# A three-stage attention and expert kernel as one program without stage borders, with the last stage's sums reordered and its normalisation on GpSimd

## Chip, cores and metric

The kernel runs on one core of one Trainium2 chip. The metric is the device time of one execution in microseconds (us). Engines: PE is TensorE, DVE is VectorE, ACT is ScalarE, POOL is GpSimd, SP is SyncE, which here only issues DMAs.

## What is computed

The input is 16 sequences of 512 tokens of width 128, all fp32. Cut to what matters:

```
x   = layernorm(x + proj(softmax(q k^T / sqrt(128)) v))       # per sequence
a   = layernorm(x) * nw + nb                                   # gate input
mask, rank = top-1 of a @ wg; rank = tokens before it with the same expert (capacity 1024)
moe = gelu(a @ inter_w[e] + b) @ output_w[e] + ob[e]           # 8 experts, inner width 512
res = gelu(a @ res_inter_w + b) @ res_output_w + b
out = layernorm(x + res * coef0 + moe * gate * coef1 + x)      # coef = softmax(a @ res_coef)
```

The last line adds x twice, once as the residual inside the block and once around it. The kernel keeps x normalised in `rows` and a per-token factor in `coef_all[..., 3]` with which that residual is weighed.

## The kernel before

**Three stages**, each a `with nc.Block()` of its own with its own buffers (`c1`, `c2`, `c3`). At the end of a block every engine waits at a barrier until all five have arrived.

Stage 1 (lines 207 to 850) does attention and the gate for 16 sequences, software-pipelined: step i does scores and softmax of sequence i, values and output projection of i-1, the normalised rows of i-2, gate and ranks of i-3. Each engine runs its list in program order; semaphores with counts tie the engines together. On PE a step is `scores`, `values` of three of four blocks, `rank`, the fourth `values` block, `project` (for i+1), `turn_xn`, `out_proj`, `turn_probs`, `logits`, `turn_probs`. `rank` waits for `maskb`, which DVE makes at the end of `gate` (L730). On DVE a step is two `row_max`, `norm_bias`, two `row_max`, `gate`, `slots_and_coefs`, `row_sums`, `z_low`, `slot_coef`, `x_norm`. On ACT it is `exps`, `gate_exp`, `normalise`, `x_high`, `o_copy`, `z_high`, `xnT_copy`, `probT_copy`. POOL does `factors` (powers, L817 and L819), `x_bias` (L810), `x_low` (L804) and `scatter` (L201), four indirect DMAs per sequence that put each token's row into its expert's slot in `slots_dram`. The last steps (i = 16, 17, 18) drain the pipeline and already start the residual network of sequences 0 and 1: `res_up` (L155 to L157), `res_gelu` (L162), `res_down` (L170 and L176), `res_keep`. SP ends the stage by waiting for all scatters and loading the first two slot tiles.

Stage 2 (lines 853 to 1107) runs 16 tiles of 512 slots through the 8 experts: `turn` (L914), `up`, `down`, `back` (L943) on PE, `e_copy` (L986) on ACT, and on POOL `give_back` (L1037), four indirect DMAs per tile into `moe_dram`. Its last steps contain `res_up` of sequence 2 and the preparation (`res_high`, `res_low`) of sequence 3.

Stage 3 (lines 1110 to 1277): PE does `res_up` and `res_down` of the remaining sequences, a step being 12 + 1 + 16 matmul calls, with the result of sequence b in PSUM bank 4 + b % 4. SP loads `moe` of a sequence only after all `give_back` DMAs are in. ACT's `weigh` makes y0 = moe * coef2 (L1164); DVE's `total` makes y1 = res * coef0 + y0 (L1211), y2 = rows * coef3 + y1 (L1216), the statistics (L1222, `moments` L44 to L50) and the variance (L1228); POOL's `factor` takes the power (L1191); DVE's `norm` (L1235) writes `res`, SP stores it. So nothing of `total` can run before the expert results are back. `res_down` of sequence b waits until the y1 of sequence b-4 has been read out of its bank.

Of the kernel before, what the change touches and what calls it, by code (L numbers as in the profile page):

```python
# [5 lines left out]
F32 = mybir.dt.float32  # L6
F32R = mybir.dt.float32r
# [6 lines left out]
P = 128  # L14
# [4 lines left out]
def build(nc, x_tok, x_T, w_attn, b_proj, small, inter_w, output_w, res_w, res_out_w, res_out_b, consts, tokens,  # L19
# [32 lines left out]
    with ExitStack() as ctx:  # L52
# [30 lines left out]
        zero_t = sb("zero_t", [P, I])  # L83
        empty_t = sb("empty_t", [P, J, RW])
# [42 lines left out]
        out2_done = sem("out2_done")  # L127
        r_kept = sem("r_kept")
        y1_ready = sem("y1_ready")
# [50 lines left out]

        def res_keep(act, b):
            act.wait_ge(out2_done, b + 1)
            act.activation(r_early[:, b], psum[4 + b][:], ACT.Copy).then_inc(r_kept, 1)
# [23 lines left out]
        with ExitStack() as c1:  # L207
            def sb1(name, shape, dt=F32):
                return c1.enter_context(nc.sbuf_tensor(name, shape, dt))

            def sem1(name):
                return c1.enter_context(nc.semaphore(name))

            bias_raw = sb1("bias_raw", [2, D])
            bias_hi = sb1("bias_hi", [2, D], F32R)
            bias_lo = sb1("bias_lo", [2, D])
            bias_sum = sb1("bias_sum", [2, D])
            w_raw = sb1("w_raw", [P, 4, D])
            a_f = sb1("a_f", [P, D])
            res_raw = sb1("res_raw", [P, I])  # L220
            xt_in = sb1("xt_in", [P, 2, T])
            x_in = sb1("x_in", [P, 2, J, D])
            xtH = sb1("xtH", [P, 2, T], F32R)
            xtL = sb1("xtL", [P, 2, T], F32R)
            xb = sb1("xb", [P, 2, J, D])
            zH = sb1("zH", [P, 2, T], F32R)
            zL = sb1("zL", [P, 2, T], F32R)
            nmax = sb1("nmax", [P, 2, J])
            rsum = sb1("rsum", [P, 2, J])
            rinv = sb1("rinv", [P, J])  # L230
            prob = sb1("prob", [P, J, T])
            probT = sb1("probT", [P, 2, J, T])
            oT = sb1("oT", [P, T])
            r1 = sb1("r1", [P, 2, J, D])
            stats = sb1("stats", [P, J, 6])
            mom = sb1("mom", [P, J, 3])
            var = sb1("var", [P, J])
            vq = sb1("vq", [P, 2, 3, J])
            rs = sb1("rs", [P, 2, 3, J])
            nb = sb1("nb", [P, 2, J])  # L240
# [1080 lines left out]
```

## Time and profile before

| | us |
|---|---|
| median of 3 runs | 462.2 (459.74 to 465.09) |
| the profiled execution | 461.49 |
| its span, first to last instruction | 459.7 |
| busy in the span: PE, DVE, ACT, POOL | 407.0, 350.2, 305.0, 238.2 |
| first PE instruction of stage 2 | at 233.59 |
| first PE instruction of stage 3 | at 357.46 |

The profile is of one execution. Times in rows are us from the start of the span. An idle time in square brackets stands before the instruction, with what ended it. Matmuls are pipelined: the time between two starts says more than the length of one.

### The profile page before, as it was taken

What the parts mean: (1) busy time and instruction counts of PE and PEld (TensorE: products, weight loads), DVE (VectorE), ACT (ScalarE), POOL (GpSimd) and SP (SyncE); (2) the same over time, 40 slices, a digit from 0 to 9 for tenths busy, and PEclk for the clock granted to TensorE, in tenths of its full rate; (3) what the DMA queues carried; (4) which work ended last, traced back from release to release, by engine and by line L of the source; (5) the groups of instructions that cost most, each with busy time, mean ns of one, the idle gap of its engine ahead of it and who ended that gap; (6) DMA issues with size and microseconds to landing.
All of it is one profiled execution on the core that took longest, in us unless ns stands there. A gap on an engine that the chain in (4) does not pass through costs nothing. (4 is left out here: it accounts for less than half of the span.)

```text
span 459.7 us, 8177 instructions
## 1 busy us (share of the span) xinstructions
PE 407.0 (89%) x2362; PEld 325.1 (71%) x2362; DVE 350.2 (76%) x1205; ACT 305.0 (66%) x614; POOL 238.2 (52%) x236
## 2 busy tenths in 40 slices
PE   5799999999999999987759999999980899999991
PEld 3567777676666666756548888888760898999991
DVE  4666888888888887763249999999930099998787
ACT  2568777778777777765447887778760476666660
POOL 4325777777777777776400666666664022221111
PEclk9899999999999999998979999999996799999997
DMA  5743244441211111200043134322110223222111
GB/s 178 256 176 107 71 162 159 158 154 57 60 55 51 29 30 55 73 9 5 10 140 95 31 101 129 116 72 70 41 34 6 93 76 109 93 91 93 56 63 67
DMA packets 26514, 39.42 MB, mean 86 GB/s; under 512 B 4656, under 2 KB 9905, under 8 KB 26470
## 3 DMA queue, kind: packets, MB, share of 16 engines
q1 hardware_dynamic: 21412, 34.35, 23.2%
q0 software_dynamic: 4096, 4.08, 2.9%
q10 hardware_dynamic: 962, 0.47, 0.4%
q8 instruction: 19, 0.31, 0.3%
q14 instruction: 25, 0.20, 0.1%
HBM read 22.10 MB, written 21.23 MB: 94 GB/s over the span
## 5 line engine op out<-in xcount | busy, mean ns | idle before, releaser
L1037 POOL DMA_INDIRECT moe_dram<-e_out,s_in x64 | 66.6, 1040 | 57.2 <-ACT e_out L986 42.2
L201 POOL DMA_INDIRECT slots_dram<-rows,slot_all x64 | 63.8, 996 | 29.7 <-issue 16.6
L176 PEld LDWEIGHTS bank<-res_out,h 128*128 128x128 f32 x512 | 68.3, 198 | 6.2 <-ACT h L162 1.3
L176 PE MATMUL bank<-res_out,h 128*128 128x128 f32 x512 | 69.3, 282 | 0.3
L162 ACT ACTIVATE h<-bank,vecs 128x512 f32<-128x512 f32 x64 | 43.3, 684 | 33.0 <-PE bank L157 33.0
L1191 POOL TENSOR_TENSOR rs<-ve,expo 128x4 f32<-128x4 f32 x16 | 18.7, 1169 | 85.5 <-DVE ve L1228 85.5
L389 PE MATMUL bank<-probT,x_in 128*128 128x512 f32 x128 | 61.0, 601 | 0.8 <-issue 0.8
L520 ACT ACTIVATE prob<-bank,nmax 128x512 f32<-128x512 f32 x64 | 43.7, 686 | 25.3 <-DVE nmax L621 25.2
L975 ACT ACTIVATE h<-bank,vecs 128x512 f32<-128x512 f32 x64 | 44.1, 689 | 15.4 <-PE bank L926 8.3
L621 DVE TENSOR_REDUCE nmax<-bank 128x1 f32<-128x512 f32 x64 | 42.6, 686 | 5.7 <-PE bank L380 5.6
L1079 DVE TENSOR_TENSOR hL<-h,hH 128x512 fp32r<-128x512 f32 x64 | 45.2, 707 | 2.2
L546 ACT ACTIVATE probT<-bank 128x512 f32<-128x512 f32 x64 | 34.8, 595 | 16.8 <-PE bank L430 16.8
L155 PE MATMUL bank<-xH,resH 128*128 128x512 f32 x64 | 30.6, 478 | 13.9 <-PEq L897 13.2
L804 POOL TENSOR_TENSOR xtL<-xt_in,xtH 128x512 fp32r<-128x512 f32 x16 | 20.5, 1283 | 32.9 <-ACT xtH L507 32.9
L389 PEld LDWEIGHTS bank<-probT,x_in 128*128 128x128 f32 x128 | 23.0, 189 | 18.5 <-issue 17.3
L430 PE MATMUL bank<-cst,prob 128*128 128x128 f32 x256 | 34.7, 280 | 0.9 <-ACT probT L546 0.9
L430 PEld LDWEIGHTS bank<-cst,prob 128*128 128x128 f32 x256 | 30.3, 149 | 1.8 <-issue 1.7
L1077 DVE CAST hH<-h 128x512 fp32r<-128x512 f32 x64 | 29.4, 460 | 1.0 <-ACT h L975 1.0
L148 DVE TENSOR_TENSOR xL<-kept_T,xH 128x512 fp32r<-128x512 f32 x16 | 11.0, 690 | 24.7 <-ACT xH L143 24.7
L378 PE MATMUL bank<-xtH,zH 128*128 128x512 f32 x64 | 27.2, 425 | 1.8 <-DVE zL L615 1.8
L924 PE MATMUL bank<-sH,wiH 128*128 128x512 f32 x64 | 28.1, 439 | 0.0
L526 ACT ACTIVATE rows<-r,nb,rs 128x128 f32<-128x128 f32 x64 | 26.2, 484 | 1.3 <-DVE nb L628 1.3
(152 smaller groups left out, 1042.6 us busy)
## 6 DMA issues: line engine op xcount, KB each, us to landing
slots_dram<-empty_t SPq DMA_DIRECT2D x4, 1056.0 KB, 6.7
s_in<-slots_dram SPq DMA_DIRECT2D x16, 264.0 KB, 2.7
xt_in<-x_T SPq DMA_DIRECT2D x16, 256.0 KB
x_in<-x_tok SPq DMA_DIRECT2D x16, 256.0 KB, 2.6
moe_dram<-zero_t SPq DMA_DIRECT2D x4, 1024.0 KB, 5.3
moe<-moe_dram SPq DMA_DIRECT2D x16, 256.0 KB, 2.9
out<-res SPq DMA_DIRECT2D x16, 256.0 KB, 2.0
wi_in<-inter_w SPq DMA_DIRECT2D x8, 256.0 KB, 3.1
```

The lines of the kernel that those rows point to most:

```text
L155: pe.matmul(psum[c][:], resH[:, q], xH[:, u], start=True, stop=False)
L162: act.activation(h2[:, u, c], psum[c][:], ACT.Gelu_apprx_tanh, bias=res_bias[:, c:c + 1])\
L176: mm = pe.matmul(R, h2[:, u, c, j * P:(j + 1) * P], res_out[:, c], start=False, stop=(c == IC - 1), skip_group_check=True)
L201: po.indirect_dma_start(out=slots_dram, out_offset=bass.IndirectOffsetOnAxis(ap=slot_all[:, b, j:j + 1], axis=0), in_=rows[:, b, j], in_of ...
L389: mm = pe.matmul(psum[6][:], x_in[:, u, k], probT[:, u, k], start=(k == 0), stop=(k == J - 1))
L430: mm = pe.transpose(psum[4 + j % 2][:, k * P:(k + 1) * P], prob[:, j, k * P:(k + 1) * P], ident)
L520: act.activation(prob[:, j], psum[j][:], ACT.Exp, bias=nmax[:, u, j:j + 1], accum_out=rsum[:, u, j:j + 1]).then_inc(prob_ready, 1)
L546: act.activation(probT[:, u, :, j * P:(j + 1) * P], psum[4 + j % 2][:].rearrange("p (k q) -> p k q", k=J), ACT.Copy)\
L621: ve.tensor_reduce(nmax[:, u, j:j + 1], psum[j][:], AX.X, ALU.max, negate=True)\
L975: act.activation(h[:, c], psum[c][:], ACT.Gelu_apprx_tanh, bias=e_bcol[:, e, c:c + 1]).then_inc(h_ready, 1)
L1037: po.indirect_dma_start(out=moe_dram, out_offset=bass.IndirectOffsetOnAxis(ap=s_in[:, t % RING, j, D:D + 1].bitcast(U32), axis=0), in_=e_o ...
L1079: ve.tensor_tensor(hL[:, u, c], h[:, c], hH[:, u, c].bitcast(F32), ALU.subtract)\
```

## The change

**One program.** The three blocks become three functions `attention()`, `experts()`, `residual()`, each of which returns its five engine functions; one `nc.Block()` at the end calls them one after the other on every engine. There is no barrier between stages. Three `with ExitStack()` groups place the large buffers so that those of later stages lie on those of earlier ones. `residual`'s buffers start behind a pad of 6144 elements, on `hH` and `hL` of the experts. Three waits are new: `r_kept` before the first `turn` on PE, `moe_zeroed` on ACT before the first expert weights, and `e_ready` of all 16 tiles on PE at step 6 of the last stage.

**Order in stage 1.** On PE `rank` moves behind all four `values` blocks and `project`, and at step 17 behind `res_down` of sequence 0; `out_proj` moves ahead of `turn_xn`. On DVE the four `row_max` stand together, and the sums of the gate (`gate_sums`) move ahead of the wait for the ranks.

**Last stage.** ACT's `weigh` now scales `rows` by coef3, which needs no expert result. DVE's `first` adds the residual network's output (y1, now four buffers), its `second` adds the expert rows straight from the loaded `moe`, followed by the statistics. `second` lags: `ended(b)` says how many sequences have had it by step b (0 before step 4, then 1, 2, 4, 5, 7, 8, 9, ...). For sequence 15 the order is reversed: expert rows first, then the residual network's output, block by block out of four banks (`last_down`). The normalisation (`norm`) moves from DVE to POOL.

```diff
-                            values(i - 1, v, range(J - 1))
-                        if real(i - 3):
-                            rank(i - 3, v)
-                        if real(i - 1):
-                            values(i - 1, v, (J - 1,))
+                        values(i - 1, v, range(J))
...
+                    if real(i - 3):
+                        rank(i - 3, v)
+                    if real(i - 1):
+                        out_proj(i - 1, v)
...
-            with nc.Block() as block:
-                @block.tensor
-                def _(pe):
+            def tensor(pe):
                     def step(b, u, k):
+                    if b == 6:
+                        pe.wait_ge(e_ready, NT)
                         for c in range(IC):
                                 res_up(pe, b, u, c)
-                            if late(b - 1):
+                        if b == NB:
+                            last_down(pe, b - 1, 1 - u, c)
+                        elif late(b - 1):
                                 res_down(pe, b - 1, 1 - u, (k - 1) % 4, c)
...
-                            act.activation(y0[:, u, j], moe[:, k, j], ACT.Copy, scale=coef_all[:, b, j, 2:3])\
+                        act.activation(y0[:, u, j], rows[:, b, j, 0:D], ACT.Copy, scale=coef_all[:, b, j, 3:4])\
...
+                def norm(b, u):
+                    po.wait_ge(mean2_ready, b + 1)
+                    po.wait_ge(rs2_ready, b + 1)
+                    wait(po, stored[u], (b // 2) * 16)
+                    for j in range(J):
+                        po.tensor_scalar(res[:, u, j], y2[:, u, j], mean2[:, u, j:j + 1], rs2[:, u, j:j + 1],
+                                         ALU.subtract, ALU.mult).then_inc(res_ready, 1)
...
+                def second(b, u, k):
+                    ve.wait_ge(moe_loaded[k], (b // 4 + 1) * 16)
+                    wait(ve, res_ready, J * (b - 1))
+                    for j in range(J):
+                        ve.wait_ge(y1_ready, J * b + j + 1)
+                        ve.scalar_tensor_tensor(y2[:, u, j], moe[:, k, j], coef_all[:, b, j, 2:3], y1[:, k, j],
+                                                ALU.mult, ALU.add).then_inc(y2_ready, 1)
+                    end(b, u)
...
                     def step(b, u, k):
...
+                    if late(b + 1) and b > EARLY + 1:
+                        res_low(ve, b + 1, 1 - u)
+                    if b <= NB:
+                        first(b - 2, (k - 2) % 4)
+                    if b == NB:
+                        last_first(NB - 1, 1 - u, (k - 1) % 4)
+                    for q in range(ended(b - 1), ended(b)):
+                        if q < NB - 1:
+                            second(q, q % 2, q % 4)
+                        else:
+                            last_second(q, q % 2, q % 4)
```

PE in a middle step of stage 1 before, from the end of the scores to the ranks:

```order
L380 MATMUL bank<-xtL,zH 128x512
L389 MATMUL bank<-probT,x_in 128x512 [waits r1_ready,probT_ready,x_loaded1]
L389 MATMUL bank<-probT,x_in 128x512 x2
L399 MATMUL bank<-maskb,upper_b 128x32 [waits gate_step,mask_ready]
L401 MATMUL bank<-tsum,ones_b 128x32
```

And the same place in the changed kernel:

```order
L363 MATMUL bank<-xtL,zH 128x512
L372 MATMUL bank<-probT,x_in 128x512 [waits r1_ready,probT_ready,x_loaded0]
L372 MATMUL bank<-probT,x_in 128x512 x3
L397 MATMUL bank<-xtH,aH 128x512 [waits prob_ready,xtL_ready]
L398 MATMUL bank<-xtH,aL 128x512
L399 MATMUL bank<-xtL,aH 128x512
L382 MATMUL bank<-maskb,upper_b 128x32 [waits gate_step,mask_ready]
L384 MATMUL bank<-tsum,ones_b 128x32
```

The first rank matmul (L399 before, L382 now) has moved behind one more values block and the three matmuls of `project`.

PE at step 17 of stage 1 before, where the ranks of sequence 14 (their last three rows are shown) stand ahead of the first `res_down` (L170, L176), and `turn_xn` of sequence 15 (L422) behind it:

```order
L404 MATMUL bank<-maskb,ident_b 128x24
L404 MATMUL bank<-maskb,ident_b 128x16
L404 MATMUL bank<-maskb,ident_b 128x8
L170 MATMUL bank<-bias_pair,ones_pair 128x512 [waits probT_ready,prep_w,res_loaded]
L176 MATMUL bank<-res_out,h 128x128 [waits h2_ready] x4
L176 MATMUL bank<-res_out,h 128x128 x12
L422 MATMUL bank<-cst,rows 128x128 [waits slot_step,xn_ready]
```

The same place now, from the last `res_up` of sequence 0 to the start of the ranks (L382):

```order
L158 MATMUL bank<-xL,resH 128x512
L171 MATMUL bank<-bias_pair,ones_pair 128x512 [waits probT_ready,prep_w,res_loaded]
L177 MATMUL bank<-res_out,h 128x128 [waits h2_ready] x4
L177 MATMUL bank<-res_out,h 128x128 x12
L382 MATMUL bank<-maskb,upper_b 128x32 [waits gate_step,mask_ready]
```

`res_down` of sequence 0 now runs before PE waits for the mask, so `turn_xn` follows the ranks at once.

DVE at the start of the last stage now, from the last `res_low` of the expert stage (L149) to the first `second` (L1170):

```order
L149 TENSOR_TENSOR xL<-kept_T,xH 128x512 [waits in2_done,xH_ready]
L1162 SCALAR_TENSOR_TENSOR y<-r_early,coef_all,y 128x128 [waits y0_ready,r_kept]
L1162 SCALAR_TENSOR_TENSOR y<-r_early,coef_all,y 128x128 x3
L1162 SCALAR_TENSOR_TENSOR y<-r_early,coef_all,y 128x128 [waits y0_ready,r_kept]
L1162 SCALAR_TENSOR_TENSOR y<-r_early,coef_all,y 128x128 x3
L149 TENSOR_TENSOR xL<-kept_T,xH 128x512 [waits in2_done,xH_ready] x2
L1162 SCALAR_TENSOR_TENSOR y<-bank,coef_all,y 128x128 [waits y0_ready,out2_done]
L1162 SCALAR_TENSOR_TENSOR y<-bank,coef_all,y 128x128 x3
L1170 SCALAR_TENSOR_TENSOR y<-moe,coef_all,y 128x128 [waits y1_ready,moe_loaded0]
```

Before, the same engine had at this place:

```order
L148 TENSOR_TENSOR xL<-kept_T,xH 128x512 [waits in2_done,xH_ready]
L897 UNCONDITIONAL_BRANCH
L1200 UNCONDITIONAL_BRANCH [waits barrier_Pool_Activation_PE_DVE_SP_release]
L148 TENSOR_TENSOR xL<-kept_T,xH 128x512 [waits in2_done,xH_ready]
L1211 SCALAR_TENSOR_TENSOR y<-r_early,coef_all,y 128x128 [waits y0_ready]
L1211 SCALAR_TENSOR_TENSOR y<-r_early,coef_all,y 128x128 x3
L1216 SCALAR_TENSOR_TENSOR y<-rows,coef_all,y 128x128 [waits y1_ready] x4
```

The barrier is gone, three `first` (sequences 0 to 2) and the preparation (`xL`) of sequences 4 and 5 now stand ahead of the first instruction that needs an expert row.

## Rows read from the trace of the kernel before

**Rows 1.** The page: PE's busy tenths in 40 slices of 11.5 us.

```profile
PE   5799999999999999987759999999980899999991
```

**Rows 2.** Who waited for whom, whole run: total us, times, longest us.

```profile
PE bank L155 <- PEq L897: 13.2, 1, 13.2
PE bank L399 <- DVE maskb L730: 10.6, 13, 3.0
PE bank L914 <- PEq L314: 6.2, 1, 6.2
```

**Rows 3.** Timeline of PE, one middle step of stage 1: start, us, what [idle before].

```profile
125.64 0.48 PE L378 MATMUL bank<-xtH,zH 128*128 128x512 f32 x1
...
128.48 2.74 PE L389 MATMUL bank<-probT,x_in 128*128 128x512 f32 x6
131.81 0.19 PE L399 MATMUL bank<-maskb,upper_b 128*128 128x32 bf16 x1 [0.59 <-DVE maskb L730]
...
137.59 0.48 PE L378 MATMUL bank<-xtH,zH 128*128 128x512 f32 x1
```

**Rows 4.** Timelines of DVE, POOL and ACT in the same step.

```profile
130.80 0.95 DVE L730 TENSOR_TENSOR maskb<-cst,cm 128x32 bf16<-128x32 f32 x1
...
133.23 1.21 DVE L658 TENSOR_TENSOR cg<-coef_all,grec 128x4 f32<-128x4 f32 x1
...
130.43 1.27 POOL L810 TENSOR_TENSOR xb<-x_in,b_vp 128x512 f32<-128x512 f32 x1
133.13 1.29 POOL L804 TENSOR_TENSOR xtL<-xt_in,xtH 128x512 fp32r<-128x512 f32 x1 [1.43 <-ACT xtH L507]
...
133.24 0.60 ACT L537 ACTIVATE oT<-bank 128x512 f32<-128x512 f32 x1 [0.19 <-PE bank L389]
```

**Rows 5.** Timelines of PE and ACT at step 17, the end of stage 1.

```profile
211.26 0.19 PE L399 MATMUL bank<-maskb,upper_b 128*128 128x32 bf16 x1 [3.02 <-DVE maskb L730]
...
211.88 5.34 PE L176 MATMUL bank<-res_out,h 128*128 128x128 f32 x32
217.06 0.60 PE L422 MATMUL bank<-cst,rows 128*128 128x128 f32 x4
...
213.19 0.24 ACT L532 ACTIVATE gex<-lgd 128x40 f32<-128x40 f32 x1
```

**Rows 6.** Timeline of POOL: the last indirect DMA before each border.

```profile
227.03 0.97 POOL L201 DMA_INDIRECT slots_dram<-rows,slot_all  x1 [0.30 <-issue]
...
350.77 0.97 POOL L1037 DMA_INDIRECT moe_dram<-e_out,s_in  x1 [0.30 <-issue]
```

**Rows 7.** First slot loads on SP's queue; landing times of s_in (225:245), then moe (352:372).

```profile
229.20 0.80 SPq L195 DMA_DIRECT2D s_in<-slots_dram  x2
...
DMA to landing us min/median/max: 2.7/2.9/3.0
...
DMA to landing us min/median/max: 2.6/3.3/4.3
```

**Rows 8.** PE at stage 3's border, two stretches with all engines, PE's last matmuls.

```profile
343.65 0.66 PE L943 MATMUL bank<-cst,eT 128*128 128x128 f32 x4 [0.78 <-ACT eT L981]
...
357.40:366.15 8.75, 8.69 (x46) 7.85 (x46) 0.69 (x1) 3.19 (x6) 0.00 (x0) 0.74 0.38 123
366.15:446.33 80.18, 79.39 (x544) 72.28 (x542) 71.75 (x316) 54.60 (x121) 16.62 (x14) 1.00 0.25 80
...
446.65 3.73 PE L176 MATMUL bank<-res_out,h 128*128 128x128 f32 x32
```

Columns of the stretches: length, busy PE, PE weight load, DVE, ACT, POOL, granted clock, DMA share, GB/s.

**Rows 9.** POOL by line; DVE's last instructions of the run.

```profile
L1191 POOL TENSOR_TENSOR rs<-ve,expo 128x4 f32<-128x4 f32 x16 | 18.7, 1169 | 85.5 <-DVE ve L1228 85.5
L798 POOL COPY bv_b<-vecs 128x128 f32<-128x128 f32 x1 | 0.3, 287 | 1.8 <-DMA bproj_row<-b_proj 1.8
...
456.04 1.12 DVE L1235 TENSOR_SCALAR res<-y,mean,rs 128x128 f32<-128x128 f32 x4 [0.19 <-issue]
```

**Rows 10.** DVE in the last stage by line: count, busy us, mean ns (366.15:446.33).

```profile
L1235 DVE TENSOR_SCALAR res<-y,mean,rs 128x128 f32<-128x128 f32 x53 | 14.8, 342 | 0.2 <-issue 0.2
```

More of the change, by code:

```diff
@@ L82, in build @@
         b_vp = sb("b_vp", [P, D])
-        zero_t = sb("zero_t", [P, I])
-        empty_t = sb("empty_t", [P, J, RW])
         tok_t = sb("tok_t", [P, NB * J], U32)
@@ L179, in res_down, with last_down @@
                 mm.then_inc(out2_done, 1)
+        def last_down(pe, b, u, j):
+            if j == 0:
+                pe.wait_ge(h2_ready, IC * (b + 1))
+            R = psum[j][:, 0:D]
+            pe.matmul(R, ones_pair[:], bias_pair[:, j], start=True, stop=False, skip_group_check=True)
+            for c in range(IC):
+                mm = pe.matmul(R, h2[:, u, c, j * P:(j + 1) * P], res_out[:, c], start=False,
+                               stop=(c == IC - 1), skip_group_check=True)
+            mm.then_inc(last_done, 1)
         def res_keep(act, b):
@@ new lines, in gpsimd, with give_back, step @@
+            def gpsimd(po):
+                def give_back(t, u):
+                    po.wait_ge(e_ready, t + 1)
+                    for j in range(J):
+                        po.indirect_dma_start(
+                            out=moe_dram,
+                            out_offset=bass.IndirectOffsetOnAxis(
+                                ap=s_in[:, t % RING, j, D:D + 1].bitcast(U32), axis=0),
+                            in_=e_out[:, u, j], in_offset=None, bounds_check=S - 1,
+                            oob_is_err=False).then_inc(e_stored[u], 16)
+                po.wait_ge(moe_zeroed, 64)
+                def step(t, e, k):
+                    if real(t - 2):
+                        give_back(t - 2, k % 2)
+                schedule(po, step)
@@ new lines, in tensor, with step @@
+            def tensor(pe):
+                def step(b, u, k):
+                    if b == 6:
+                        pe.wait_ge(e_ready, NT)
+                    for c in range(IC):
+                        if late(b, EARLY + 1):
+                            res_up(pe, b, u, c)
+                        if b == NB:
+                            last_down(pe, b - 1, 1 - u, c)
+                        elif late(b - 1):
+                            res_down(pe, b - 1, 1 - u, (k - 1) % 4, c)
+                for b in range(EARLY + 1, NB + 1):
+                    step(b, b % 2, b % 4)
@@ new lines, in scalar, with weigh, step @@
+            def scalar(act):
+                def weigh(b, u):
+                    wait(act, y1_ready, J * (b - 1))
+                    for j in range(J):
+                        act.activation(y0[:, u, j], rows[:, b, j, 0:D], ACT.Copy, scale=coef_all[:, b, j, 3:4])\
+                            .then_inc(y0_ready, 1)
+                def step(b, u, k):
+                    for c in range(IC):
+                        if late(b):
+                            res_gelu(act, b, u, c)
+                        if c == 1:
+                            weigh(b - 1, 1 - u)
+                    if late(b + 2):
+                        res_high(act, b + 2, u)
+                act.wait_ge(s_ready, NB)
+                for b in range(EARLY):
+                    weigh(b, b)
+                res_high(act, EARLY + 2, EARLY % 2)
+                for b in range(EARLY + 1, NB + 1):
+                    step(b, b % 2, b % 4)
```

1747 lines of the change are left out of this document (854 added, 893 removed).

## The prediction

> **What bounds the kernel now.** I read the page first for where PE stands still: its busy digits are 9 or close to it in most slices, 7 to 8 around slice 19, 5 in slice 21 and 0 in slice 31 [rows 1]. PE is the bound in all three stages, so what matters is where it waits and what ends the wait. The list of waits names three places [rows 2]: 13.2 us once ahead of the last stage, 6.2 us once ahead of the expert stage, and 10.6 us in 13 pieces for `maskb` in stage 1. The first two are ended by PE's own sequencer, which is the barrier.
>
> How long a barrier costs is read from what came before it. POOL's last indirect DMA ends at 228.0 at the first border and at 351.74 at the second [rows 6]. The first PE instructions behind them start at 233.59 and 357.46, 5.6 and 5.7 us later: the barrier follows POOL, whatever PE has to do. But the data that POOL sent is there earlier: the slot loads, which wait for the scatters to land and stand ahead of the barrier, are issued at 229.20 [rows 7], 1.2 us after POOL.
>
> Then the step of stage 1 on PE's timeline [rows 3]: from 125.64 to 137.59 it takes 11.95 us, and the only hole is 0.59 us for `maskb`. In the last stage PE is busy 79.39 of 80.18 us [rows 8], DVE 71.75.
>
> **The change part by part**, against the profiled execution of 461.49 us (span 459.7 and 1.8 around it).
>
> *Stage 1, middle steps.* `rank` moves from behind three values blocks to behind four and `project`. Three blocks take 2.74 us [rows 3], so one takes 0.91; with `project` (three matmuls) the ranks come over 1.5 us later in the order, and the hole of 0.59 is covered. It occurs in 13 steps, which would give 7.6 us. What is late next is `out_proj`, now directly behind `rank`: it waits for oT, which ACT can copy only once the values are done and `x_high` is off its list. Before, oT is made from 133.24 to 133.84 [rows 4], 7.6 to 8.2 us into the step. Now the values are done 0.3 us earlier (0.59 less of hole, 0.28 less for the ranks inside them), the `row_max` stand together and ACT is done some 0.6 us sooner, so oT is ready about 7.4 to 7.6 us into the step; PE reaches `out_proj` at 2.84 + 4 x 0.91 + 0.75 + 0.28 = 7.5. So nothing or 0.1 to 0.2 us of new wait. The DVE chain behind the ranks (slots, z_low, x_norm) ends about 12.4 us into the step, 1.0 after the next step begins, where `row_max` can start at 1.0: no slack is left there. I take 0.40 us a step, 13 x 0.40 = 5.2 us; the ends are 0 and 7.6.
>
> Two DVE instructions in this step take 0.95 and 1.21 us [rows 4]; both end when a POOL instruction that runs beside them ends (xb at 131.70, xtL at 134.42). The Trainium skill, page "SBUF — State Buffer", section "Who interferes with whom", says that a VectorE instruction with two SBUF inputs and a GpSimd instruction reading SBUF lock each other out for a whole instruction; the trace agrees with it, with these two rows. For stage 1 this is inside the bounds above: `maskb` comes some 0.6 us earlier, before xb starts.
>
> *End of stage 1.* PE waits 3.02 us for the mask of sequence 14 and only then starts `res_down`, which takes 5.34 us instead of 3.7 because it starts cold, and `turn_xn` of sequence 15 follows at 217.06 [rows 5]. With `res_down` first, from 208.2, it is over at 212.7; the ranks follow, and the slots of sequence 14 wait for gex, which is there at 213.43 [rows 5]. So `turn_xn` starts at about 214.15, 2.9 us earlier, and with it logits, mask, slots and scatter of sequence 15, the chain that sets the first border. POOL's scatter of 14 does not move (it waits for gex either way) and is over at 220, ahead of 15's. I take 2.9; the ends are 0 and 3.6.
>
> *First border.* PE now waits for the first slot tile: 229.20 + 2.9 [rows 7] = 232.1 instead of 233.59: 1.5 us. The expert weights are split before that. `r_kept`, which is new ahead of it, comes over 5 us earlier and costs nothing. Ends: 1.2 and 1.7.
>
> *Second border.* PE's last instruction of the expert stage starts at 343.65 [rows 8]; 0.45 us later, at 344.1, it can begin `res_up` of sequence 3, whose inputs are ready (xL at 342). That is 13.3 us before 357.46. It stays warm: the first step took 8.75 us at a granted clock of 0.74, later ones (80.18 / 12) 6.68 at 1.00 [rows 8]: 2.1 us. What must be there: ACT copies the last tile until 344.9, then weighs sequences 0 and 1 (1.2 us each) and makes xH of 4, so the gelus of 3 begin at 347.9 and end at 351.7, where `res_down` of 3 needs them at about 351.6. I give 0.3 us for that, and get back 0.8 that the stretch before spent waiting [rows 8]. The end of PE's work then moves from 450.4 (446.65 + 3.73) by 13.3 + 2.1 + 0.8 - 0.3 = 15.9 us.
>
> Whether this holds rests on DVE, which is in order. Its first `second` waits for expert rows. POOL ends at 351.74, the loads go out 1.2 later and land after 2.6 to 4.3 [rows 7]: 356 to 357.3. Ahead of it stand the xL of 4 and 5, so PE can go on through step 5, until 344.1 + 3 x 6.6 = 363.9. The xL of 6 follows `second` of 0 (2.9 us): 359.6 to 361. Cover left: 3 to 4 us. Then DVE has to catch up. Its work per sequence is 71.75 / 14 = 5.1 us (14 powers by POOL in the stretch [rows 8]); `norm` leaves it, 14.8 / 53 x 4 = 1.1 us [rows 10], so 4.0 stay, against 6.6 of PE. A step with two `second` has 4.0 + 2.9 = 6.9, with one 4.0. DVE ends the catch-up without PE waiting.
>
> POOL takes the normalisation: per sequence one power, 1.17 us, and four 128x128 instructions that the trace has on POOL only as a COPY, 0.29 us, or as a whole power, 1.17 us [rows 9]. So between 2.3 and 5.8 us per sequence, under 6.6 in both cases. I take 0.35, near the COPY, which has the same shape. The Trainium skill, "GPSIMD Engine Reference", section "Elementwise — side-by-side cycle accounting", gives at best 1.8 cycles per element at 1.2 GHz; as an estimate that is 0.19 us for 128 elements and its dispatch, so the sum would be the same.
>
> *The tail.* Before, PE ends at 450.4 and the span 9.3 us later: DVE is a sequence behind, its last `norm` starts at 456.04 [rows 9]. Now DVE has done `first` of 14 and half of 15 while PE works; behind PE's end T come the rest of `second` of 14 (1.2), the last sum, statistics and moments of 15 (2.8), the power 1.1, four norms 1.4, the store 2.5: T + 9.0. I take 0.3 us of gain; with norms at 1.17 it would be a loss of 3.0.
>
> *Memory placement and the other new waits* cost nothing: the experts' `hH` and `hL` have been read before `back` of the last tile, and step 6 comes long after the last copy of experts' output.
>
> Sum: 5.2 + 2.9 + 1.5 + 15.9 + 0.3 = 25.8; 461.49 - 25.8 = 435.7. The runs' median is 0.7 above the profiled execution: 436.
>
> **The rivals.**
>
> *The mask's wait is replaced by another in stage 1.* For it: no slack at `row_max`, and oT within 0.1 us. Against it: PE's own work is 11.36 us a step and every engine else is below. Then 5.2 falls away: 441.
>
> *The last stage pays a wait per step.* In-order ACT has `weigh` between the gelus, DVE lags. Half a microsecond in each of 13 steps is 6.5: 442.5. Against it: 0.8 us was lost in the whole stretch before, with DVE fuller than now.
>
> *The kernel gets slower: norm on POOL locks DVE out in the last stage.* DVE's `second` reads two SBUF tensors, and rows 4 show such instructions standing until POOL's ends. Of each norm instruction's length p all could fall on DVE: 4.0 + 4p per sequence. DVE starts on the expert rows at 356 - 9.6 = 346.4 and has 16 sequences, less 4.6 us done ahead, and 5.5 us of power, norms and store behind: it reaches the old span of 459.7 at 4.0 + 4p = 7.1, p = 0.77. At p = 1.17, the power's row, the time would be 346.4 + 16 x 8.7 - 4.6 + 5.5 + 1.8 = 488. At p = 0.35 it is 5.4 a sequence, under 6.6, and nothing happens. The section on interference named above makes such blocking the rule; as a mechanism it decides only above the p given.
>
> *The change doesn't do what it says*: if the barrier's time were the landing of POOL's DMAs, it would stay as a wait of DVE. The slot loads issued 1.2 us behind POOL speak against it, and PE would have cover until 363.9 anyway.
>
> **How the numbers follow.** Forecast 436 with its own range of 432 to 439.5: 0.68. Stage 1 without gain, 441: 0.18. Waits in the last stage, 442.5: 0.09. POOL locking DVE, 488: 0.03. Otherwise, near no change: 0.02. The range for 8 in 10 reaches down to 430.5 (all 7.6 us of stage 1, more at its end and in the last stage) and up to 444 (both smaller rivals, and most of their sum). A change of 1% is about what the measurement of this kernel can tell from none: faster by over 1% 0.95, within 1% 0.02, slower 0.03.
>
> **What would show each step right or wrong.** In the profile after: steps of stage 1 at 11.5 us with no wait at the ranks, or with one at `out_proj` or the scores instead; `turn_xn` of 15 within 3 us behind the first `res_down`; the first `turn` at the landing of s_in; no PE hole over 1 us between the last `back` and the end, and a clock of 1.0 there; POOL's norm at 0.3 to 0.5 us; DVE's xL of 6 ahead of PE's step 6. The prediction is wrong if PE waits for xL in the last stage, if norm takes more than 0.77 us, or if the step of stage 1 stays at 11.9.

## The result and the profile after

The changed kernel takes 445.7 us (median of 4 runs, 444.90 to 447.51) where the kernel before, run beside it, takes 462.1; the ratio of the two is 0.965, interval 0.958 to 0.971. Six more runs of it (e0 below) give the same: 445.6 against 462.6. It is 16 to 17 us faster, not the 26 forecast, and outside the predicted range. The profiled execution took 447.51, its span 445.7, so in this pair of profiles 14.0 us of span are to be explained against 25.8.

The page after, the span and the rows that answer to [rows 1]:

```profile
span 445.7 us, 8153 instructions
...
PE   4799999999999999988939999999999999999960
...
PEclk9799999999999999999969999999999999999995
```

The zero of slice 31 (counted from 1) is gone, and from slice 22 to 38 PE is busy 90% or more, at 0.90 or more of the full clock. But the last slice is now 0, and the one ahead of it 6: PE ends there, and other work follows.

The list of PE's waits (total us, times, longest us), where [rows 2] had two barriers and `maskb`:

```profile
PE bank L874 <- DMA s_in<-slots_dram: 5.7, 1, 5.7
PE bank L348 <- DMA bproj_row<-b_proj: 3.8, 1, 3.8
PE bank L420 <- ACT oT L517: 2.4, 5, 1.3
```

The same middle step of stage 1 as in [rows 3], on PE, with the DVE, ACT and ranks rows that answer to [rows 4]:

```profile
126.55 0.47 PE L361 MATMUL bank<-xtH,zH 128*128 128x512 f32 x1
...
129.40 3.59 PE L372 MATMUL bank<-probT,x_in 128*128 128x512 f32 x8
...
133.53 0.19 PE L382 MATMUL bank<-maskb,upper_b 128*128 128x32 bf16 x1
...
133.91 1.16 PE L420 MATMUL bank<-w_vp,oT 128*128 128x128 f32 x8
134.90 0.60 PE L405 MATMUL bank<-cst,rows 128*128 128x128 f32 x4
...
138.12 0.48 PE L361 MATMUL bank<-xtH,zH 128*128 128x512 f32 x1
...
131.46 0.19 DVE L711 TENSOR_TENSOR maskb<-cst,cm 128x32 bf16<-128x32 f32 x1
...
133.28 0.57 ACT L517 ACTIVATE oT<-bank 128x512 f32<-128x512 f32 x1
```

The step takes 11.57 us. `maskb` is ready 1.9 us ahead of the ranks and takes 0.19 us instead of 0.95; oT (L517) is ready at 133.85, just in time for `out_proj` (L420) at 133.91. There is no hole.

End of stage 1 and first border, on PE, POOL and SP, answering to [rows 5 to 7]:

```profile
202.06 1.16 PE L420 MATMUL bank<-w_vp,oT 128*128 128x128 f32 x8 [1.25 <-ACT oT L517]
...
204.52 1.06 PE L427 MATMUL bank<-vecs,kept_T 128*128 128x10 f32 x8 [0.87 <-ACT kept_T L521]
...
208.30 0.39 PE L171 MATMUL bank<-bias_pair,ones_pair 128*128 128x512 f32 x1
...
213.04 0.63 PE L405 MATMUL bank<-cst,rows 128*128 128x128 f32 x4 [0.38 <-DVE lsel L624]
...
223.50 0.97 POOL L212 DMA_INDIRECT slots_dram<-rows,slot_all  x1 [0.30 <-issue]
...
225.68 0.81 SPq L206 DMA_DIRECT2D s_in<-slots_dram  x2
...
229.07 1.09 PE L874 MATMUL bank<-cst,s_in 128*128 128x128 f32 x4 [5.73 <-DMA s_in<-slots_dram]
```

The first two rows are step 16, where the new order makes PE wait; more on them below.

Second border, and the stretch behind it (columns as in [rows 8]):

```profile
339.69 0.66 PE L903 MATMUL bank<-cst,eT 128*128 128x128 f32 x4 [0.78 <-ACT eT L941]
...
340.10 0.48 PE L156 MATMUL bank<-xH,resH 128*128 128x512 f32 x1
...
347.58 0.97 POOL L997 DMA_INDIRECT moe_dram<-e_out,s_in  x1 [0.30 <-issue]
...
353.56 1.14 DVE L1170 SCALAR_TENSOR_TENSOR y<-moe,coef_all,y 128x128 f32<-128x128 f32 x4 [3.98 <-DMA moe<-moe_dram]
...
340.00:353.00 13.00, 13.00 (x91) 11.84 (x89) 4.61 (x14) 10.74 (x27) 6.73 (x7) 1.00 0.13 30
353.00:428.00 75.00, 75.00 (x519) 68.61 (x518) 59.15 (x257) 48.52 (x103) 65.07 (x70) 1.00 0.31 99
```

PE goes on 0.41 us behind the first `back` matmul of the last tile. DVE waits 4.0 us for the expert rows, and PE does not notice: 88 us without a hole.

The tail, on PE, DVE and POOL, and POOL's norm by line:

```profile
429.13 1.11 PE L188 MATMUL bank<-res_out,h 128*128 128x128 f32 x8
...
433.66 0.17 DVE L1202 TENSOR_SCALAR ve<-var 128x4 f32<-128x4 f32 x1
...
432.38 3.14 POOL L1144 TENSOR_SCALAR res<-y,mean,rs 128x128 f32<-128x128 f32 x4 [0.17 <-issue]
435.49 1.02 POOL L1137 TENSOR_TENSOR rs<-ve,expo 128x4 f32<-128x4 f32 x1
436.68 3.12 POOL L1144 TENSOR_SCALAR res<-y,mean,rs 128x128 f32<-128x128 f32 x4 [0.17 <-issue]
...
L1144 POOL TENSOR_SCALAR res<-y,mean,rs 128x128 f32<-128x128 f32 x64 | 56.6, 895 | 2.7 <-issue 2.3 <-POOL rs L1137 0.4
```

PE ends at T = 429.13 + 1.11 = 430.24 and the span at 445.7: 15.5 us, where it was 9.3. The variance of sequence 15 is ready at 433.83, but POOL normalises sequence 14 until 435.49 and only then takes the power. The last norm ends at 439.80, and the span 5.9 us later, although the store lands 2.0 us after its issue.

Position by position, in both profiles, with the prediction's term beside:

| from | to | gained there, us | predicted |
|---|---|---|---|
| start | scores of step 15 (185.31, now 184.28) | 1.0 | 5.2 |
| there | `turn_xn` of 15 (217.06, now 213.04) | 3.0 | 2.9 |
| there | first `turn` (233.59, now 229.07) | 0.5 | 1.5 |
| there | last `back` (343.65, now 339.69) | -0.6 | 0 |
| there | PE's end (450.38, now 430.24) | 16.2 | 15.9 |
| there | end of the span | -6.2 | 0.3 |

The sum is 14.0. Two places are wrong: the middle steps of stage 1 and the tail.

The first row also holds 1.7 us of low clock in the profile after, which e0 below deals with. The profile of e2, whose edit is in the tail alone, has the same first two steps as the kernel before. Down to PE's end it gives, row by row, 2.6, 3.0, 1.2, -0.2 and 16.2 us. With the tail's -6.2 that is 16.6, close to the medians' 16.4.

### The profile page after: what moved, and what is told of

The parts are those of the page before. It is cut to its first block and busy times, and to the rows that moved or that the text cites. A ratio compares the mean times of both kernels' runs of the same rounds, so it can differ in the third digit from the quotient of the medians.

```text
span 445.7 us, 8153 instructions
## 1 busy us (share of the span) xinstructions
PE 408.9 (92%) x2365; PEld 326.0 (73%) x2365; DVE 323.3 (73%) x1141; ACT 302.2 (68%) x614; POOL 291.8 (65%) x300
## 5 line engine op out<-in xcount | busy, mean ns | idle before, releaser
L177 PEld LDWEIGHTS bank<-res_out,h 128*128 128x128 f32 x480 | 62.1, 191 | 6.1 <-ACT h L163 1.3
L177 PE MATMUL bank<-res_out,h 128*128 128x128 f32 x480 | 63.2, 276 | 0.3
L1144 POOL TENSOR_SCALAR res<-y,mean,rs 128x128 f32<-128x128 f32 x64 | 56.6, 895 | 2.7 <-issue 2.3
L372 PE MATMUL bank<-probT,x_in 128*128 128x512 f32 x128 | 57.6, 593 | 0.8 <-issue 0.8
L935 ACT ACTIVATE h<-bank,vecs 128x512 f32<-128x512 f32 x64 | 44.0, 688 | 15.9 <-PE bank L886 11.4
L600 DVE TENSOR_REDUCE nmax<-bank 128x1 f32<-128x512 f32 x64 | 43.8, 691 | 8.0 <-PE bank L363 8.0
L372 PEld LDWEIGHTS bank<-probT,x_in 128*128 128x128 f32 x128 | 24.1, 189 | 25.2 <-issue 24.0
L1137 POOL TENSOR_TENSOR rs<-ve,expo 128x4 f32<-128x4 f32 x16 | 17.1, 1069 | 15.1 <-DVE ve L1202 15.1
L798 POOL TENSOR_TENSOR rs<-vq,expo 128x8 f32<-128x8 f32 x16 | 26.2, 1637 | 0.0
```

Source lines behind the costliest of these rows:

```text
L177: mm = pe.matmul(R, h2[:, u, c, j * P:(j + 1) * P], res_out[:, c], start=False, stop=(c == IC - 1), skip_group_check=True)
L372: mm = pe.matmul(psum[6][:], x_in[:, u, k], probT[:, u, k], start=(k == 0), stop=(k == J - 1))
L600: ve.tensor_reduce(nmax[:, u, j:j + 1], psum[j][:], AX.X, ALU.max, negate=True)\
L935: act.activation(h[:, c], psum[c][:], ACT.Gelu_apprx_tanh, bias=e_bcol[:, e, c:c + 1]).then_inc(h_ready, 1)
L1144: po.tensor_scalar(res[:, u, j], y2[:, u, j], mean2[:, u, j:j + 1], rs2[:, u, j:j + 1], ALU.subtract, ALU.mult).then_inc(res_ready, 1)
```

## The experiments

The kernel before, measured beside them, has medians of 462.5 to 463.0. Times are medians; "T" is the end of PE's last matmuls in that run's profile. In rows, PEld is PE's weight load, and PEq, POOLq and SPq are an engine's instruction queue.

**The changed kernel again (e0, no edit).**

> The changed kernel itself again, for a second profile. Question: steps 0 and 1 of stage 1 took 12.0 and 11.4 us instead of 11.3 and 10.4, with a granted clock of 0.50 between 20 and 24 us. Theory A: this is the chance of one execution; the second profile has step 1 starting at about 21.4 and the clock near 0.9 there, and the time is 445.7 or up to 1.7 less. Theory B: the changed program starts cold by its own making; step 1 starts at 22.1 again. The tail (15.5 us from the start of PE's last step end to the end of the span) should recur within 0.3 us in either case.

445.57 us (444.24 to 447.14). Its profile starts step 1 at 22.18 again, with a clock of 0.50. That looked like theory B, but the next run decided for A: in its profile the same program text at this place ran at full clock. The clock's stretches, first of the changed kernel, then of the next experiment (columns as in [rows 8]):

```profile
20.00:22.00 2.00, 1.45 (x7) 1.48 (x8) 0.71 (x1) 1.22 (x3) 1.92 (x2) 0.50 0.16 29
22.00:24.00 2.00, 2.00 (x8) 1.61 (x7) 0.19 (x1) 0.87 (x2) 0.00 (x0) 0.50 0.30 102
```

```profile
20.00:22.00 2.00, 1.44 (x11) 1.31 (x12) 0.71 (x1) 1.68 (x4) 1.94 (x2) 1.00 0.09 15
22.00:24.00 2.00, 2.00 (x10) 1.65 (x9) 1.58 (x3) 1.18 (x4) 0.00 (x0) 1.00 0.37 116
```

In the first PE runs at 1.2 GHz, in the second at 2.4. Step 2 begins at 33.51 there and at 31.82 here: 1.7 us. PE was busy 7.7 of the 10 us ahead of it in the first, at a granted clock of 0.87, and 7.0 in the second, at 1.00. Of the 13 profiles of this study, five have the slow steps 0 and 1 (12.0 and 11.4 to 11.5 us instead of 11.3 and 10.4), with the old order of stage 1 (e3) among them as well as the new. It is a matter of the execution, and the pair that the table compares happened to have it on one side only.

**DVE normalises the last two sequences (e2).**

> Edit: only the last two sequences (14 and 15) are normalised on DVE, behind the variance of 15. Theory A (the tail is lost by POOL: norm of 14 delays factor of 15 by 1.7 us, norm of 15 takes 3.1 instead of 1.1, and the span ends 5.9 us after POOL's last norm where the store alone needs 2.5): DVE's last norm ends at T + 6, the span at T + 8.5 against T + 15.5, so 7.0 us less than the changed kernel, about 438.7. Theory B (the end follows POOL's last instruction, now the power of 15 at T + 4.7, by 5.9 us): 4.9 us less, 440.8. Theory C (the 3.4 us behind the last store are there whatever the engine): 3.6 us less, 442.1.

```diff
                 for b in range(NB):
                     factor(b, b % 2)
-                    norm(b, b % 2)
+                    if b < NB - 2:
+                        norm(b, b % 2)
```

with `norm(14)` and `norm(15)` as DVE's last work. 440.17 us, 5.4 less than the changed kernel. POOL's and DVE's last instructions of its timeline:

```profile
431.27 1.09 POOL L1137 TENSOR_TENSOR rs<-ve,expo 128x4 f32<-128x4 f32 x1 [1.70 <-DVE ve L1212]
...
432.56 1.12 DVE L1181 TENSOR_SCALAR res<-y,mean,rs 128x128 f32<-128x128 f32 x4 [0.25 <-POOL rs L1137]
```

DVE is done at 433.68, the store lands at about 435.7, and the span ends at 438.2. That is 5.8 us behind POOL's power (432.36): theory B, T + 10.7. Theory A fails by 2 us.

The trace also shows what stands in between. At the end of the block POOL's queue has a DRAIN instruction (its line, count, shortest/median/longest ns, first and last start), first in e2, then in e5 below:

```profile
L1302 POOLq DRAIN  x1: 6767/6767/6767, 431.2 to 431.2; - x1
```

```profile
L1332 POOLq DRAIN  x1: 3122/3122/3122, 451.0 to 451.0; - x1
```

In e2 it ends at 438.0, 5.65 us behind POOL's power, and the other engines are released 0.2 us later. In e5 it ends at 454.16, 0.07 behind POOL's last instruction.

**POOL works last (e6).**

> Edit: as the kernel with DVE's norm for the last two sequences, and POOL writes one small memset once the last store has landed, which changes no output. Theory B (the end of the program comes about 5.9 us after POOL's last instruction): POOL is done some 3.5 us later than in e2 (at 435.9 instead of 432.4 on its profile's clock), so the time is 3.5 us longer than e2, 443.7. Theory C (what follows the last store is the same whatever POOL does): within 0.3 us of e2's 440.2.

```diff
+                po.wait_ge(stored[1], 16 * NB // 2)
+                po.memset(rs2[:, 0], 0.0)
```

444.45 us, 4.3 more than without the memset; theory B gave 3.5. Its last row, with a span of 442.7:

```profile
436.72 0.10 POOL L1152 MEMSET rs<- 128x4 f32 x1 [3.41 <-DMA out<-res]
```

From its end to the end of the span are 5.9 us, the third time. Theory C is out: what ends the program follows POOL, whatever POOL's last instruction is.

**Three blocks again (e5).**

> Edit: the changed kernel with the same functions, buffers and order, but in three blocks again, so with both barriers. At the first border PE starts 5.6 us behind POOL's last scatter (1.0 us later than now), at the second 5.6 us behind POOL's last indirect DMA, 14.1 us later than now, and starts cold (2.1 us): 17.2 us in all, which is what the prediction's terms say of the barriers. Theory A (the 5.9 us between POOL's last instruction and the end of the span belong to a block in which POOL has issued indirect DMAs, and the third block has none): the tail gets back 3.4 us, and the time is 445.6 + 17.2 - 3.4 = 459.4. Theory B (they come behind any last work of POOL): 462.8. Rival: part of the 17.2 us is caught up by DVE being less behind, under 458.

```diff
         with nc.Block() as block:
             @block.sync
             def _(sp):
                 attend_sync(sp)
...
+        with nc.Block() as block:
+            @block.sync
+            def _(sp):
                 expert_sync(sp)
```

459.21 us, theory A to 0.2 us. PE's waits, and POOL's last norm, with a span of 456.6:

```profile
PE bank L156 <- PEq L1311: 13.2, 1, 13.2
PE bank L874 <- PEq L1290: 6.9, 1, 6.9
...
450.97 3.12 POOL L1144 TENSOR_SCALAR res<-y,mean,rs 128x128 f32<-128x128 f32 x4 [0.17 <-issue]
```

From the last `back` to T are 106.2 us, in the changed kernel 90.5: the second barrier costs 15.6 (predicted 15.9). From `turn_xn` of 15 to the first `turn` are 17.2 us instead of 16.0: 1.1 for the first. This is a low reading: in eight of the ten profiles without barriers the stretch takes 15.3 to 15.6 us, which makes it 1.6 to 1.9. And here, with the same norm on POOL, the span ends 2.5 us behind it (454.09), with the store. So the 5.9 us belong to the end of a block in which POOL has issued indirect DMAs. The blocks of [rows 6] were such blocks: their DRAINs end 5.3 us behind POOL's last instruction, and PE started 5.6 to 5.7 us behind it. The third block of the kernel before was not, and its DRAIN ends 0.08 us behind POOL. All 16 ends of blocks with such DMAs in the 13 profiles show 5.3 to 5.65 us, the three without show 0.1. No run varied the number or kind of POOL's DMAs, so that they are the reason is inferred from this sorting. One program moved this cost to the end of the run.

**Nothing of POOL's in the tail (e7).**

> Edit: as e2, and the powers of the last two sequences are not POOL's either: ACT takes the square root of the variance (its table is loaded ahead, by a root of something else whose result is not used), DVE the reciprocal, then norm. POOL's last instruction is the norm of sequence 13, 2 us before PE ends. Theory B (the end followed POOL): the span ends with the store, norm of 15 at T + 6.2, end at T + 8.7 to 9, 1.7 to 2.0 us less than e2: 438.3. Theory C (4.5 us always pass between the last norm and the end): 440.2 less at most 0.3. If ACT's table is loaded in the tail after all, 1.3 us come on top.

```diff
+                    act.activation(root[:, b % 2], ve2[:, b % 2], ACT.Sqrt).then_inc(root_ready, 1)
...
+                    ve.reciprocal(rs2[:, b % 2], root[:, b % 2]).then_inc(rs2_ready, 1)
+                    norm(b, b % 2)
```

439.09 us: 1.1 less than the run with POOL's powers. In its profile, with a span of 437.5, DVE's last norm is

```profile
433.93 1.11 DVE L1188 TENSOR_SCALAR res<-y,mean,rs 128x128 f32<-128x128 f32 x4 [0.21 <-DVE rs L1242]
```

and the span ends 2.5 us behind it, T + 8.9. POOL's DRAIN is still 5.65 us behind its last norm, but it is over at 431.86 and nobody waits for it. The tail is as short as before (9.3). It was expected to gain 1.7 to 2.0, and the profile's tail did (10.7 to 8.9); the medians show 1.1.

**All norms on DVE (e1).**

> Edit: norm of all 16 sequences goes back to DVE (1.1 us each, one sequence behind the sums), POOL keeps only the power. Theory A (POOL's norm only cost in the tail; DVE has room for 5.1 us per sequence against 6.6 of PE, and PE does not wait while DVE catches up): the same as e2, 440.2. Theory B (DVE cannot catch up: 82 us of work from 349 on, where PE ends at 430): PE waits for xL or for a bank, or the tail starts late, 1 to 4 us more than e2: 441 to 444. Theory C (POOL's norm with its two SBUF inputs held DVE back in the middle): 1 us less than e2.

```diff
                         if q < NB - 1:
                             second(q, q % 2, q % 4)
                         else:
                             last_second(q, q % 2, q % 4)
+                        if q > 0:
+                            norm(q - 1, (q - 1) % 2)
```

441.61 us, 1.4 more than e2, so theory A is not met. PE waits nowhere in the last stage, though DVE is busy 32.1 of 33 us between 362 and 395. Of theory B the milder part holds, "the tail starts late": the tail is 11.7 us against e2's 10.7, because DVE's norm of 14 (431.09, 1.11 us) now stands ahead of the last sum of 15. POOL's power of 15 ends at 436.17, and the span 5.9 us behind it. So all of `norm` on POOL costs 4.0 us against all of it on DVE, and POOL's norm for the first 14 sequences buys about 1. Theory C falls with two rows, DVE's `second` in the changed kernel and here:

```profile
L1170 DVE SCALAR_TENSOR_TENSOR y<-moe,coef_all,y 128x128 f32<-128x128 f32 x60 | 17.1, 345 | 6.4 <-DMA moe<-moe_dram 4.0 <-POOL res L1144 2.4
```

```profile
L1161 DVE SCALAR_TENSOR_TENSOR y<-moe,coef_all,y 128x128 f32<-128x128 f32 x60 | 17.0, 345 | 4.1 <-DMA moe<-moe_dram 3.9
```

345 ns with POOL's norm beside it and 345 without. Of the 60 in the changed kernel, 17 begin while a norm of POOL is running; 14 of these take 348 ns or less, the longest 453.

**Stage 1's order undone (e3).**

> Edit: the order of the middle steps of stage 1 on PE and DVE is put back (ranks ahead of the last values block, turn_xn ahead of out_proj, row_max in two pairs, the gate's sums behind the ranks); step 17 keeps res_down ahead of the ranks. As predicted the order is worth 5.2 us: 450.9. By the steps of the two traces it is worth 0.37 us in each of 13 steps less 0.55 in two early ones, 3.7 us: 449.4, and the early cold clock is not of its making. If the order also makes the early cold clock, or gives nothing otherwise, it is worth about 1.0: 446.7.

```diff
                     if real(i - 1):
-                        values(i - 1, v, range(J))
+                        values(i - 1, v, range(J - 1))
+                    if real(i - 3) and i != NB + 1:
+                        rank(i - 3, v)
+                    if real(i - 1):
+                        values(i - 1, v, (J - 1,))
...
                     if real(i):
-                        for j in range(J):
-                            row_max(i, u, j)
+                        row_max(i, u, 0)
+                        row_max(i, u, 1)
```

and so on as before. 448.33 us: by the medians the order of the middle steps is worth 2.8, less than either 5.2 or 3.7 and more than 1.0. Its steps from 5 on take 11.93, the changed kernel's 11.57 (one of them 11.83); step 4 takes 12.22 against 11.94; its steps 2 and 3 take 10.79 and 11.16, the changed kernel's 11.32 and 11.76. Both profiles have the slow first steps, and step 14 starts at 175.24 against 172.82: 2.4 us, and 2.9 at step 15 (187.16 against 184.28). The new order gives some of this back where the pipeline drains. From the scores of step 15 to the first `res_up` of sequence 0, this run and the kernel before take 19.9 us, the changed kernel 21.2: PE waits 1.25 us for oT and 0.87 for `kept_T` in step 16 (the rows at 202.06 and 204.52 above). PE's end is at 431.16 here, 430.24 in the changed kernel and 429.85 in its second profile. So profiles with the same slow start show about 1 us at PE's end where the medians show 2.8. Executions with and without the slow first steps are mixed in the medians, and their shares are not known.

**turn_xn first (e4).**

> Edit: in the changed order only the swap of out_proj and turn_xn is undone (turn_xn first). Theory A: the 0.55 us that steps 2 and 3 lost come from turn_xn standing behind out_proj, so that kept_T and the logits come late; steps 2 and 3 are back at 10.8 and 11.2 us, the steady step stays at 11.56: 1.1 us less, 444.6. Theory B: out_proj in front is what lets DVE's chain begin earlier; without it the steady step goes back towards 11.9: up to 4 us more, 449.7. Theory C: no difference (within 0.3 us), the early steps are limited by something else.

```diff
-                    if real(i - 1):
-                        out_proj(i - 1, v)
                     if real(i - 2):
                         turn_xn(i - 2, u)
...
+                    if real(i - 1):
+                        out_proj(i - 1, v)
```

446.67 us (444.60 to 447.76), not distinguishable from the changed kernel. The profile tells more. In step 2 there are no ranks yet, and PE comes to `out_proj` too early. The changed kernel's step 2 (it begins at 33.51), then this one's (31.85):

```profile
40.63 0.97 PEld L420 LDWEIGHTS bank<-w_vp,oT 128*128 128x128 f32 x8 [0.44 <-ACT oT L517]
...
41.62 0.60 PE L405 MATMUL bank<-cst,rows 128*128 128x128 f32 x4
...
43.09 0.52 PEld L427 LDWEIGHTS bank<-vecs,kept_T 128*128 128x128 f32 x4 [0.23 <-ACT kept_T L521]
```

```profile
38.79 0.60 PE L405 MATMUL bank<-cst,rows 128*128 128x128 f32 x4
39.12 0.97 PEld L420 LDWEIGHTS bank<-w_vp,oT 128*128 128x128 f32 x8
```

With `turn_xn` ahead the wait for oT is covered; step 2 takes 10.78 again, but step 3 11.64 (11.76 before the edit) and the steady step 11.65. So theory A holds for step 2 alone, and more than half of what it gains is lost later. Step 14 starts at 171.00 here; in e2, which has the same steps 0 and 1, at 171.26. In step 3 the wait for oT is gone, too, but PE now waits 0.38 us at `turn_xn` for DVE's `lsel`, behind the ranks.

**Both together (e8).**

> Edit: as e7 (nothing of POOL in the tail), and turn_xn stands ahead of out_proj in steps 2 and 3 of stage 1 only. By the traces of e4 and e2 these two steps give 0.56 and 0.13 us: 0.7 us less than e7, 438.4, with steps 2 and 3 at 10.8 and 11.65 and the steady step at 11.57. Rival: what the early steps gain comes back as a longer step 4 or 7, and the time is e7's 439.1.

```diff
+                    early = isinstance(i, int) and i < 4
+                    if early and real(i - 2):
+                        turn_xn(i - 2, u)
                     if real(i - 1):
                         out_proj(i - 1, v)
-                    if real(i - 2):
+                    if not early and real(i - 2):
                         turn_xn(i - 2, u)
```

438.66 us (e7: 439.09), no difference that can be told. Its steps 2, 3 and 4 take 10.78, 11.64 and 12.60, together 35.02; in e7 they take 11.35, 11.77 and 11.94, together 35.06. The rival was right: step 4 takes it back.

**Only stage 1's order, in the kernel before (e9).**

> Edit: the kernel before with only stage 1's new order (PE and DVE, step 17 with it); three blocks, last stage as before. Theory A (the parts add up): middle 2.8 us, end of stage 1 3.0 us, and since the first barrier follows POOL's last scatter, all of it reaches the end: 5.8 us less, 462.9 - 5.8 = 457.1. Theory B (as predicted): 5.2 + 2.9 = 8.1 less, 454.8. Theory C (only the middle steps count behind a barrier): 460.1. The last tail stays 9.3 us.

```diff
                         if real(i - 1):
-                            values(i - 1, v, range(J - 1))
-                        if real(i - 3):
-                            rank(i - 3, v)
-                        if real(i - 1):
-                            values(i - 1, v, (J - 1,))
+                            values(i - 1, v, range(J))
...
+                        if real(i - 3):
+                            rank(i - 3, v)
```

456.89 us, theory A to 0.2 us by the medians. At `turn_xn` of 15 the middle and the end of stage 1 are worth 5.6 us together, with barriers (211.48 against 217.06) or without (211.47 in e2). Of this 4.6 reach PE's end in the profiles (T = 445.77 against 450.38). The tail is 9.3 (span 455.0).

**Pairs of row_max (e10).**

> Edit: the changed kernel with norm_bias between two pairs of row_max again. Theory A (norm_bias behind four row_max makes rows, turn_xn and kept_T late, and this is the 0.2 to 0.5 us that steps 2 and 3 still lose): steps 2 and 3 fall by 0.2 to 0.5 us, the steady step by up to 0.2, since PE's wait for kept_T (0.3 us, 16 times) goes; up to 3 us less than the changed kernel, 443 to 445. Theory B (the four row_max together start ACT's exps earlier, and that carries the step): the steady step grows by 0.1 to 0.3, up to 448.5. Theory C: within 0.5 us of 445.6.

```diff
                     if real(i):
-                        for j in range(J):
-                            row_max(i, u, j)
+                        row_max(i, u, 0)
+                        row_max(i, u, 1)
                     if real(i - 2):
                         norm_bias(i - 2, u)
+                    if real(i):
+                        row_max(i, u, 2)
+                        row_max(i, u, 3)
```

457.71 us, 12.1 more, outside all three theories; B had the direction, but gave at most 2.9. Steps alternate between 12.55 and 12.96. Waits in the window from 60 to 180 us, first here, then in the changed kernel:

```profile
PE bank L420 <- ACT oT L517: 10.3, 9, 1.3
...
DVE nb L607 <- POOL rs L799: 9.8, 8, 1.5
...
POOL xtL L786 <- ACT xtH L487: 14.6, 10, 1.7
```

```profile
PE bank L420 <- ACT oT L517: 0.5, 2, 0.3
...
DVE nb L607 <- POOL rs L796: 2.1, 10, 0.6
...
POOL xtL L783 <- ACT xtH L487: 0.2, 1, 0.2
```

DVE waits at `norm_bias` for POOL's power (1.2 us a step), and now two `row_max` stand behind that wait. With them ACT's `exps` and all that ACT does behind them come late: `x_high`, for which POOL waits (1.5 us), and oT, for which PE waits (1.1). The loop is closed as far as these rows show it. Whether POOL's lateness feeds back into its own powers was not tried. The sign is clear: without the four `row_max` together, the new order of PE would have been a loss of 9 us.

## Why the prediction was wrong where it was

*Second border*: right, 15.9 against 16.2 in the profiles and 15.6 by e5. So were its reasons: the barrier follows POOL, PE goes on at once and warm, DVE has cover. PE never waited for xL.

*End of stage 1*: 2.9 against 3.0, but in part by luck. From the first `res_up` of sequence 0 to `turn_xn` of 15 the kernel before takes 11.9 us and the changed one 7.6. That is 4.3 gained, more than forecast; 1.3 of it is lost ahead, in steps 15 and 16, for which the prediction had no term.

*First border*: 1.5 forecast, 0.5 in the pair, 1.2 in the profiles of e0 and e2. `turn_xn` of 15 moved by 4.0 us in the pair and POOL's last scatter by 3.5, because POOL now issues the eight scatters of 14 and 15 without a gap (214.50 to 224.47). In the pair the first slot load also took 3.4 us from issue to PE instead of 2.9.

*Stage 1, middle steps* (the term of 5.2): wrong, 2.8 by e3 and 2.6 by e2's profile. The 0.40 a step is nearly right (0.36), and no wait of PE's matmuls for the mask is left. The step that failed is "It occurs in 13 steps". The 13 waits of [rows 2] include the 3.02 us at step 17, which the term for the end of stage 1 also counts, and one of 0.91 at step 16. Only 11 are in middle steps (4 to 14), and 11 x 0.36 is 4.0. The new order also changes steps in which that wait did not occur. Steps 2 and 3 lose 0.53 and 0.60 us by it. In step 2 the reason is that PE arrives early at `out_proj` (e4); in step 3 that edit gives back only 0.12, and the rest is not traced. Step 4 gains only 0.28. I priced the steady step and did not walk through the filling and the draining pipeline. On top of that the profiled pair had 1.7 us of low clock on one side, which is why the table shows only 1.0. The condition "oT is ready about 7.4 to 7.6 us into the step" (7.3 in the step shown) rests on the four `row_max` together, to which I gave 0.6 us inside that estimate; e10 shows 12 us hanging on it.

*The tail* (the term of 0.3): wrong by 6.5 us, the largest error. It has two parts. First, the norm: "I take 0.35, near the COPY" should have been the power's row. It measures 0.78 us alone and 0.90 on average. The four norms of 15 take 3.1 instead of 1.4, and the norm of 14 stands before the power of 15, a queue that the working left out (1.7). 9.0 + 1.7 + 1.7 is T + 12.4, and e5 measures 12.1. The bound that I named, a loss of 3.0, is close to this 2.8, but by luck: it was for norms of 1.17 us and no queue. Second, the end of the block: another 3.4 us (e5, e6, e7), which no term held. It could have been seen. I read in [rows 6] that each barrier comes 5.6 us behind POOL, and used it to price what the change removes. The last block's end is a barrier too, and one program makes it of the same kind: POOL's DRAIN, 5.65 us.

*The rival on locking* is refuted at its premise. With norm at 0.90 us, above the p of 0.77 if all of it fell on DVE, DVE's instructions kept their 345 ns. POOL's are the ones that stretch: 0.78 us alone, up to 1.32 beside DVE. The Trainium skill, page "SBUF — State Buffer", section "Who interferes with whom", says that whichever of the two starts first holds the ports and the other blocks for a whole instruction; the trace of the last stage does not show this of DVE. Of its 17 `second` instructions that begin under a norm, 14 are not longer, and the longest wait is 0.11 us. Seven of its 16 smallest ones for the variance (L1202) take 0.38 us instead of 0.17. Here the measurement decides.

The two errors, 2.4 and 6.5 us, are 8.9 of the 9.4 us by which the medians' gain (16.4) falls short of 25.8; in the profiled pair the clock comes on top. e8 is not distinguishable from e7. The version of e7 beats both kernels: 439.1 us, 0.947 of the kernel before (interval 0.944 to 0.951), and 6.5 less than the changed one.

## What to carry to other kernels

When a barrier is removed, ask where its cost goes: if it came from one engine's closing work, that work still has to be done at the program's end, so this engine should finish early. Do not leave the last items of a pipeline to the slow engine that has room in the middle: room in the steady state says nothing of the tail, and there every queue ahead of the last item counts. And price a new order also in the steps where the pipeline fills and drains, and together with the order of its partner engine: the edit that looked like a detail carried the gain.

## What the hardware did unexpectedly

- A block in which POOL issued indirect DMAs does not end before 5.8 to 5.9 us behind POOL's last instruction, be it a power, a tensor_scalar or a memset (e1 and e2, the changed kernel, e6). The first 5.65 us of this lie in a DRAIN of POOL's queue, although in e2 the last of these DMA instructions ended 86 us ahead of POOL's last instruction (345.87 and 432.36). Where the last store lands later than that, as in e7, it costs nothing. Without such DMAs in the block the end comes with the last store, 2.5 us behind its issue (e5).
- POOL's 128x128 tensor_scalar with two per-partition operands takes 0.78 us alone, 2.7 times its COPY of the same shape (0.29) [rows 9], and 1.04 beside a busy DVE (four in 4.16 us at 400.00). The same instruction on DVE takes 0.34 [rows 10].
- PE's clock between 20 and 24 us was 0.50 in five of 13 executions and 0.83 to 1.00 in the others, also where the instructions up to there are the same: 1.7 us in a run of 446.
